# Running maxima of layer 2's gated attention: transposed rows of eight tiles and two selector products in place of a diagonal and one product

### What does this kernel compute?

```python
# layer 2 attention of x (32 sequences, 64 tokens, 128 wide; NH = 8 heads of 16), q = layernorm(x), k = v = ctx
gate_in = jnp.concatenate([q, k, v], axis=-1)
ig = jnp.transpose(gate_in @ igate_w.T + igate_b, (0, 2, 1))
fg = jnp.transpose(gate_in @ fgate_w.T + fgate_b, (0, 2, 1))
...
log_f_cum = jnp.cumsum(jax.nn.log_sigmoid(fg), axis=-1)
log_fg_mat = log_f_cum[:, :, :, None] - log_f_cum[:, :, None, :]
log_D = jnp.where(ltr, log_fg_mat + ig[:, :, None, :], -jnp.inf)
max_log_D = jnp.max(log_D, axis=-1, keepdims=True)
D = jnp.exp(log_D - max_log_D)
qk = jnp.einsum('bhsd,bhtd->bhst', qh, kh) / jnp.sqrt(jnp.float32(dh))
C = qk * D
normalizer = jnp.maximum(jnp.abs(jnp.sum(C, axis=-1, keepdims=True)), jnp.exp(-max_log_D))
h = jnp.einsum('bhst,bhtd->bhsd', C / (normalizer + EPS_BACKEND), vh)
# then a norm of each head's 16 numbers, times norm_w; x = x + tanh(g_xattn[2]) * that
```

### What was edited?

The running maxima are no longer laid on a diagonal for each tile. The transposed rows are kept in the order of a tile within its group of eight and a head, with two groups side by side, which four products of 64 by 64 with the identity do in place of one transpose. The scanned maxima are split into a rounded part and the rest; each is multiplied once for each group by a negated 0/1 mask of heads (`nh8`), by VectorE and by GpSimd. ScalarE makes eight selectors (`sel`) at the start of the part. In the loop two products in fp32r, with the tile's selector as weights, spread the two parts over the rows. The negated maxima for the normaliser are taken directly from the bank.

```diff
...
 SPLIT_PACK = {"sgate0": "sh0", "sup0": "sh0", "gate0": "ga0", "upp0": "up0", "down0": "dn0"}
 
 H2, HD2 = 8, 16
+NT2 = P // (2 * H2)
 
 
 E3, F3 = 8, 256
...
     "p2": [("wq1", D), ("wc1", D), ("wkrep1", 64), ("wv1", HD1), ("iota128", P), ("batch64", 1), ("hm8", 8)],
     "p3": [("w1", HID), ("w2", CH * D), ("conv1", 3 * HID), ("convb1", HID)],
     "p4": [("wgh2", 16), ("wgk2", 16), ("wgv2", 16), ("bg2", 16), ("norm2", D), ("triu2", P), ("same2", P),
-           ("i64", 64), ("hm16", 4), ("neg2", 64)],
+           ("nh8", H2), ("hm16", 4), ("neg2", 64)],
     "p5": [("wg2", HID), ("wu2", HID), ("wd2", CH * D)],
     "p6": [("wq3", D), ("wk3", D), ("wv3", D), ("wp3", D), ("bq3", 1), ("bk3", 1), ("bv3", D), ("bp3", D)],
     "p7": [("router3", E3), ("iota8", E3), ("before", P), ("tile_starts", NT), ("iota23", R3), ("token", NT), ("spare", R3)],
...
 
     k.ctx = ctx.enter_context(k.nc.sbuf_tensor("ctx", [P, NT, D], k.f32))
     for pack in LATE_PACKS:
+        if pack == "p3":
+            with ExitStack() as rounded:
+                k.sel2, k.max_hi, k.max_lo = (rounded.enter_context(k.nc.sbuf_tensor(n, [P, NT2 * P], mybir.dt.float32r)) for n in ("sel2", "max_hi", "max_lo"))
         add_pack(k, ctx, pack)
     k.col["kv1"] = k.col["all_p2"][:, 2 * D:2 * D + 64 + HD1]
 
...
         return ap.rearrange("p (t h) -> p t h", t=NT)
 
     gates = room(2 * TH).rearrange("p (t g) -> p t g", t=NT)
-    lf, tmp, F, a, aT, amT, nam, nrm, mean, var = (room() for _ in range(10))
+    lf, tmp, F, a, aT, amT, am_lo, nrm, mean, var = (room() for _ in range(10))
+    am_hi = k.scoped("am_hi", [P, TH], mybir.dt.float32r)[:, :]
+    sel = k.sel2
+    max_hi, max_lo = (v[:, :].rearrange("p (g h s) -> p g h s", g=NT // NT2, h=H2) for v in (k.max_hi, k.max_lo))
+    sel_done, hi_done, lo_ready, lo_done = (k.sem(n) for n in ("sel2", "max2_hi", "max2_lo_ready", "max2_lo"))
     wkv = room(2 * H2)
     wkv_done = k.sem("gate_weights2")
     negb = k.negb
     hs = k.arena[:, 3, :].rearrange("p (j t n) -> p j t n", j=2, t=NT)
     ks = k.arena[:, 4:6, :]
-    ms = k.arena[:, 6, 0:2 * W].rearrange("p (i h s) -> p i h s", i=2, h=H2)
     qs = k.arena[:, 6, 2 * W:4 * W].rearrange("p (i j h s) -> p i j h s", i=2, j=2, h=4)
     hc = k.arena[:, 7, :].rearrange("p (t h d) -> p t h d", t=NT, h=H2)
     hn = k.h[:, :, :].rearrange("p t (h d) -> p t h d", h=H2)
...
 
     ks_zero, ks_loaded, v_done, hs_a, hs_d, gate_bank, own_s, f_neg, f_log, F_bank, F_done = (k.sem(n) for n in (
         "keys2_zero", "keys2_loaded", "values2", "queries2_act", "queries2_dve", "gate2_bank", "own2", "f_neg", "f_log", "F_bank", "F_done"))
-    aT_bank, aT_done, amT_done, am_bank, nam_done, ms_done, qs_done, B_bank, z_done, D_done = (k.sem(n) for n in (
-        "aT2_bank", "aT2", "amaxT", "amax_bank", "minus_amax", "minus_amax_diag", "queries2_blocks", "logD_bank", "logD", "D2"))
+    aT_bank, aT_done, amT_done, am_bank, qs_done, B_bank, z_done, D_done = (k.sem(n) for n in (
+        "aT2_bank", "aT2", "amaxT", "amax_bank", "queries2_blocks", "logD_bank", "logD", "D2"))
     qk_bank, C_done, o_bank, raw_done, n_arg, n_exp, hc_done, sq_done, var_done, rs_done, x_done = (k.sem(n) for n in (
         "qk2_bank", "C2", "out2_bank", "out2_raw", "norm2_arg", "norm2_exp", "centred2", "squared2", "var2", "rstd2", "x2_done"))
 
...
                     pool.wait_ge(qk_bank, t - 1)
                 G.tensor_tensor(qs[:, t % 2, :, :, :], hs[:, :, t, :][:, :, None, :].broadcast_to([P, 2, 4, S]),
                                 col["hm16"][:, None, :, None].broadcast_to([P, 2, 4, S]), ALU.mult).then_inc(qs_done, 1)
-                if t == 0:
-                    pool.wait_ge(nam_done, 1)
-                if t >= 2:
-                    pool.wait_ge(B_bank, t - 1)
-                G.tensor_tensor(ms[:, t % 2, :, :], th(nam)[:, t, :][:, :, None].broadcast_to([P, H2, S]),
-                                col["i64"][:, None, :].broadcast_to([P, H2, S]), ALU.mult).then_inc(ms_done, 1)
+                if t == 1:
+                    pool.wait_ge(lo_ready, 1)
+                    for g in range(NT // NT2):
+                        G.tensor_tensor(max_lo[:, g, :, :], am_lo[:, g * S:(g + 1) * S][:, None, :].broadcast_to([P, H2, S]),
+                                        col["nh8"][:, :, None].broadcast_to([P, H2, S]), ALU.mult).then_inc(lo_done, 1)
 
         @block.scalar
         def _(act):
+            act.wait_ge(k.loaded["p4"], 16)
+            for j in range(NT2):
+                i = nc.scalar.activation(sel[:, j * P:(j + 1) * P], col["same2"], ACT.Copy, scale=col["hm8"][:, j:j + 1])
+            i.then_inc(sel_done, 1)
             norm_scalar(k, act, 2, k.x, k.h, transposed_scalar(k, act, 1, ps[0:4]))
             act.wait_ge(k.hT_done, 2 * NQ)
             for b in range(2):
...
             own(V.tensor_tensor(th(a), ig, th(F), ALU.subtract))
             dve.sem_inc(F_done, 1)
             dve.wait_ge(aT_done, 1)
-            for b in range(2):
-                c = slice(S * b, S * (b + 1))
+            for g in range(NT // NT2):
+                c = slice(S * g, S * (g + 1))
                 i = V.tensor_tensor_scan(amT[:, c], aT[:, c], aT[:, c], -BIG, ALU.max, ALU.max)
             i.then_inc(amT_done, 1)
+            dve.wait_ge(amT_done, 1)
+            own(V.tensor_copy(am_hi, amT))
+            V.tensor_tensor(am_lo, amT, am_hi, ALU.subtract).then_inc(lo_ready, 1)
+            for g in range(NT // NT2):
+                V.tensor_tensor(max_hi[:, g, :, :], am_hi[:, g * S:(g + 1) * S][:, None, :].broadcast_to([P, H2, S]),
+                                col["nh8"][:, :, None].broadcast_to([P, H2, S]), ALU.mult).then_inc(hi_done, 1)
             dve.wait_ge(am_bank, 1)
-            V.tensor_scalar(nam, ps[7][:, 0:TH], -1.0, None, ALU.mult).then_inc(nam_done, 1)
-            dve.wait_ge(nam_done, 1)
-            V.tensor_tensor(nrm, nam, F, ALU.subtract).then_inc(n_arg, 1)
-            own(V.tensor_scalar(amT[:, 0:P], col["norm2"], k.tg[:, 2:3], None, ALU.mult))
-            gain = amT[:, 0:P]
+            V.scalar_tensor_tensor(nrm, ps[7][:, 0:TH], -1.0, F, ALU.mult, ALU.subtract).then_inc(n_arg, 1)
+            own(V.tensor_scalar(aT[:, 0:P], col["norm2"], k.tg[:, 2:3], None, ALU.mult))
+            gain = aT[:, 0:P]
 
             def wide(ap, q):
                 return th(ap)[:, q * TQ:(q + 1) * TQ, :, None].broadcast_to([P, TQ, H2, HD2])
...
             pe.wait_ge(F_done, 1)
             nc.tensor.matmul(ps[5][:, 0:TH], col["triu2"], lf, start=True, stop=True).then_inc(F_bank, 1)
             pe.wait_ge(F_done, 2)
-            nc.tensor.transpose(ps[6][:, 0:P], a, col["ident"]).then_inc(aT_bank, 1)
+
+            def turned(bank, src):
+                for b in range(2):
+                    r = slice(S * b, S * (b + 1))
+                    for g in range(NT // NT2):
+                        i = nc.tensor.matmul(bank[r, g * S:(g + 1) * S], src[r, g * S:(g + 1) * S], col["ident"][r, r], start=True, stop=True)
+                return i
+
+            turned(ps[6], a).then_inc(aT_bank, 1)
             pe.wait_ge(amT_done, 1)
-            nc.tensor.transpose(ps[7][:, 0:P], amT, col["ident"]).then_inc(am_bank, 1)
+            turned(ps[7], amT).then_inc(am_bank, 1)
+            pe.wait_ge(sel_done, 1)
             pe.wait_ge(ks_loaded, 64)
             pe.wait_ge(v_done, 3)
 
             for t in range(NT):
-                pe.wait_ge(ms_done, t + 1)
+                g, j = divmod(t, NT2)
+                if j == 0:
+                    pe.wait_ge(hi_done, g + 1)
+                    pe.wait_ge(lo_done, g + 1)
+                pe.wait_ge(qs_done, t + 1)
                 if t >= 2:
                     pe.wait_ge(z_done, t - 1)
-                nc.tensor.matmul(ps[t % 2][:, :], col["same2"], ms[:, t % 2, :, :].rearrange("p h s -> p (h s)"), start=True, stop=False)
+                for i, m in enumerate((max_hi, max_lo)):
+                    nc.tensor.matmul(ps[t % 2][:, :], sel[:, j * P:(j + 1) * P], m[:, g, :, :].rearrange("p h s -> p (h s)"), start=i == 0, stop=False)
                 nc.tensor.matmul(ps[t % 2][:, :], k.identb[:, :], negb[:, None, :].broadcast_to([P, H2, S]), start=False, stop=True).then_inc(B_bank, 1)
                 if t >= 2:
                     pe.wait_ge(C_done, t - 1)
...
         "wgv2": np.concatenate([ig[:, 2 * D:].T, fg[:, 2 * D:].T], 1),
         "bg2": rows(np.concatenate([a["L2_xattn_igate_b"], a["L2_xattn_fgate_b"]])), "norm2": rows(a["L2_xattn_norm_w"]),
         "triu2": (same & (i[:, None] <= i[None, :])).astype(f), "same2": same.astype(f),
-        "i64": (i[:, None] % S == np.arange(S)[None, :]).astype(f),
+        "nh8": -(i[:, None] % H2 == np.arange(H2)[None, :]).astype(f),
         "hm16": ((i[:, None] % 64) // HD2 == np.arange(4)[None, :]).astype(f),
         "neg2": np.where(i[:, None] % S <= np.arange(S)[None, :], f(0), f(-1e30)).astype(f),
```

### What did one profiled run look like?

One profiled execution on the slowest core, in us unless ns is written; L12 is line 12 of the kernel. 1 busy time (PEld: TensorE's weight loads), 2 busy tenths in 40 slices (PEclk: granted clock), 3 DMA queues, 4 the chain that ended last, 5 costly groups with the idle time before them and its releaser, 6 DMA issues. The chain is left out here.

```text
span 832.0 us, 10622 instructions
## 1 busy us (share of the span) xinstructions
PE 634.7 (76%) x3344; PEld 469.4 (56%) x3348; DVE 545.2 (66%) x1428; ACT 373.4 (45%) x674; POOL 346.7 (42%) x394
## 2 busy tenths in 40 slices
PE   6848969999999966999946897498614526478893
PEld 5636648888888854677643346365402415343682
DVE  5575636666666648589659676549889877663353
ACT  4564335555555524365423554434548633322230
POOL 5877026666666660001936003765130060316252
PEclk9966989999999968799967997589957657669797
DMA  9000064454344259000000000200000000001213
GB/s 342 39 2 0 1 139 130 128 126 130 126 127 127 89 199 259 2 1 1 2 0 1 1 1 1 51 1 1 1 0 0 1 1 2 1 6 61 72 39 124
DMA packets 31560, 48.53 MB, mean 58 GB/s; under 512 B 7904, under 2 KB 16224, under 8 KB 30480
## 3 DMA queue, kind: packets, MB, share of 16 engines
q1 hardware_dynamic: 30256, 45.28, 18.8%
q0 software_dynamic: 1248, 2.57, 1.0%
HBM read 42.57 MB, written 5.26 MB: 57 GB/s over the span
## 5 line engine op out<-in xcount | busy, mean ns | idle before, releaser
L502 POOL TENSOR_TENSOR act_lo<-w_dn,act_hi 128x512 fp32r<-128x512 f32 x88 | 114.0, 1295 | 99.7 <-ACT act_hi L568 99.7
L724 DVE TENSOR_TENSOR work<-bank,w_ga 128x512 f32<-128x512 f32 x88 | 60.9, 692 | 75.0 <-PE bank L332 62.2
L568 ACT CAST act_hi<-w_dn 128x512 fp32r<-128x512 f32 x88 | 54.6, 621 | 89.9 <-DVE w_dn L733 89.9
L733 DVE TENSOR_TENSOR w_dn<-bank,work 128x512 f32<-128x512 f32 x88 | 59.8, 680 | 0.0
L251 ACT ACTIVATE h<-x,shift,rstd 128x128 f32<-128x128 f32 x72 | 30.3, 483 | 58.3 <-POOL shift L242 58.3
L237 POOL TENSOR_SCALAR shift<-mv 128x4 f32<-128x4 f32 x24 | 7.0, 290 | 118.6 <-DVE mv L218 117.1
L575 ACT ACTIVATE bank<-bank 128x512 f32<-128x512 f32 x88 | 51.1, 580 | 2.8 <-PE bank L332 1.5
L1516 PE MATMUL bank<-w_p,arena 128*128 128x512 f32 x96 | 45.8, 629 | 2.0 <-ACT arena L1442 1.7
L1055 PEld LDWEIGHTS bank<-arena,work 128*128 128x128 f32 x256 | 32.3, 197 | 20.8 <-ACT work L1032 20.2
L330 PE MATMUL bank<-hT_hi,hi_gate 128*128 128x512 f32 x88 | 35.8, 407 | 6.5 <-DVE w_dn L733 5.9
L1279 PE MATMUL bank<-arena 128*128 128x512 f32 x64 | 36.3, 655 | 2.9 <-DVE arena L1168 1.5
(11 more groups left out here) (437 smaller groups left out, 1786.5 us busy)
## 6 DMA issues: line engine op xcount, KB each, us to landing
w_ga<-combine SPq DMA_DIRECT2D x32, 256.0 KB, 3.3
w_ga<-combine SPq DMA_DIRECT2D x16, 224.0 KB, 3.1
w_ga<-combine SPq DMA_DIRECT2D x16, 192.0 KB, 3.0
w_ga<-combine SPq DMA_DIRECT2D x16, 160.0 KB, 2.9
w_ga<-combine SPq DMA_DIRECT2D x16, 128.0 KB, 2.9
w_ga<-combine SPq DMA_DIRECT2D x16, 96.0 KB, 2.6
w_p<-p_dram SPq DMA_DIRECT2D x1, 1536.0 KB, 8.8
sorted_x<-zero SPq DMA_DIRECT2D x1, 1483.5 KB, 22.0
```

What stands on the lines that cost most here:

```text
L502: G.tensor_tensor(act_lo[:, i % 3, :], act3[:, i % 3, :], act_hi[:, i % 3, :], ALU.subtract).then_inc(lo_done, 1)
L568: nc.scalar.copy(act_hi[:, i % 3, :], act3[:, i % 3, :]).then_inc(hi_done, 1)
L724: V.tensor_tensor(prod[:, i % 4, :], ups[i % 3][:, :], wb[:, i % NB, :], ALU.mult).then_inc(prod_done, 1)
L733: V.tensor_tensor(act3[:, i % 3, :], gates[i % 3][:, :], prod[:, i % 4, :], ALU.mult).then_inc(act_done, 1)
```

### What were the times without the change?

| what | value |
|---|---|
| time, median of 3 runs | 832.38 us (831.9 to 833.95) |
| the profiled execution: its time | 833.95 us |
| the profiled execution: its span | 832.0 us |
| TensorE busy | 634.7 us (76%) |
| VectorE busy | 545.2 us (66%) |
| ScalarE busy | 373.4 us (45%) |
| GpSimd busy | 346.7 us (42%) |
| mean granted TensorE clock | 0.84 of full |

### Did it help?

Run time went down by 0.62%.

| what | before | changed |
|---|---|---|
| time, median of 20 runs each | 832.37 us | 827.82 us |
| ratio changed to before | | 0.9938 (95% interval 0.9923 to 0.9953) |
| the profiled execution: time / span | 833.95 / 832.0 us | 828.29 / 826.3 us |
| TensorE busy | 634.7 us | 632.1 us |
| GpSimd busy | 346.7 us | 333.1 us |

The change gained 0.5 to 0.6%: 4.6 us between the two medians, whose plain quotient is 0.9945 and lies inside the interval. In the two profiled executions the touched part is 5.7 us shorter, which is their whole difference: 0.3 us lost ahead of the loop, 6.8 us gained in it, 0.8 us lost behind it. Executions of the changed kernel spread from 823.35 to 831.37 us, so 4.6 and 5.7 us do not contradict each other.

A forecast was written before the change was run, and what follows sets the result against it. The prediction took TensorE to set the pace in the first tiles and VectorE later. It summed 2.4 + 1.8 + 2 + 2 - 1 + 0.8 - 0.3 = 7.7 us gained, giving 824.7 us, likely 821.5 to 828.5.

The forecast's parts named there:

- the terms add up to 8.2: The loop's four forecast gains: 2.4 us (tiles 2 to 6), 1.8 (first two), 2 (tiles 7 to 15), 2 (GpSimd's relief).
- 0.96 us becomes 0.48: TensorE's spreading product in each loop tile: two single-pass products 0.24 us apart replace the FP32 one, minus 0.48 us a tile.
- Tiles 2 to 6: Loop tiles at full clock with TensorE setting the pace: 0.48 us saved in each, 2.4 us in all.
- The first two tiles, at the low clock: Start of the loop: halving the pair's 2.05 us gives some 0.9 us a tile, 1.8 us.
- In tiles 7 to 15 VectorE was to decide: Later loop tiles: VectorE sets the pace, so faster products only remove some of its waiting for TensorE, taken as 2 us.
- GpSimd disturbing it: VectorE's subtraction L1737, 1214 ns against 687: GpSimd slows it; half the 0.53 us excess and like excesses go, 2 us.
- The preparation: Before the loop: extra VectorE operations and small products cost about 1 us; the bank path and negation, about 0.8 us, go.
- The eight selectors: Made by ScalarE before the loop, where it waits for the norm: 0.3 us lost.
- The forecast's way to a slower kernel: Before the first tile: rounded selector operands make VectorE, ScalarE and GpSimd collide by some 6 us, about 836 us; slower 0.03.

### Why was the prediction near, and where its terms were off?

The main cause of the gain is in two halves that need each other. TensorE spreads the maxima in 0.57 us a tile instead of 0.96, and it sets the pace of all but two of the sixteen tiles; at full clock these fell from 3.18 to 2.81 us. And GpSimd, relieved of one product a tile, slows VectorE less in its bursts, the operations that normalise four finished tiles at a time. TensorE has to wait for such a burst in two tiles, the long ones, and they fell from 5.15 to 4.26 us. From the first spreading product to the last the loop went from 52.0 to 45.2 us. Four kernels show how the halves combine:

| | GpSimd with its product each tile | GpSimd without |
|---|---|---|
| one FP32 product | 832.37 us (before); 832.73 us in the new layout, ratio to before 1.0009 | 832.22 us, 1.0004 |
| two single-pass products | 836.61 us, 1.0035 | 827.82 us, 0.9938 (the change) |

Neither half alone gains anything clear, and the faster products alone, with GpSimd's product put back in, make the kernel slower than before (1.0035, 1.0018 to 1.0053): TensorE then waits 2.45 us in each of two of VectorE's bursts, and the granted clock falls to half for the work that follows. With five useless products in each of these waits the clock stayed up, the loop took 48.0 us in place of 54.0, and 829.63 us were measured.

Point by point, with 824.7 us forecast and 827.82 us measured. The gain was 4.6 us by the medians and 5.7 us in the profiled part, where 7.7 were forecast; in the loop it was 6.8 us where the terms add up to 8.2.

- "0.96 us becomes 0.48": the mechanism was right, the size off. Two single-pass products were priced by two in a row in layer 0, 0.24 us apart; here the first follows small FP32 products, and the pair cost 0.57 us. That is 0.39 us a tile off the product and 0.37 us a tile off the period. With the bf16 product ahead of the pair the period fell further to 2.70 us. Tiles 2 to 6, counted from 0, were to give 2.4 us and gave 1.7 (15.82 to 14.12 us).
- The first two tiles, at the low clock, were to give 1.8 us: they gave 1.1 us (6.79 to 5.69 us from the first product to that of the third tile). The windows (columns: length, busy us of TensorE, its weight loads, VectorE, ScalarE, GpSimd, then the granted clock) show why, before:

```profile
545.00:547.00 2.00, 2.00 (x8) 1.27 (x7) 1.29 (x2) 0.63 (x1) 1.26 (x2) 0.96 0.00 0
```

and in the changed kernel:

```profile
545.00:547.00 2.00, 2.00 (x7) 1.41 (x6) 1.29 (x2) 0.63 (x1) 0.36 (x2) 0.69 0.00 0
```

  Between the two levels of 0.50 and 1.00, a mean of 0.96 puts the rise at about 545.2 us and a mean of 0.69 at about 546.2 us. Before, the second tile (543.40 to 546.22) ended at full clock; in the changed kernel the clock rose only as the third tile was about to begin (546.35), so both tiles ran at half clock almost whole. By these estimates the clock took from the second tile what the products gave: the first tile gained 1.2 us (3.97 to 2.79), the second lost 0.1 us (2.82 to 2.90).
- In tiles 7 to 15 VectorE was to decide: this step failed, though its size came out, which is luck. The forecast's own row of a steady tile in which TensorE never waits, 576.75 to 579.93 us, is tile 11 and spoke against it. TensorE sets the pace there too, except in the two tiles that hold a burst: with the FP32 product put back and GpSimd left light, the ordinary tiles were back at 3.18 us, while the long one stayed at 4.27. The 4.0 us gained there (29.41 to 25.39 us) are six ordinary tiles at 0.37 us, 2.2 us, and 1.8 us of GpSimd's relief in two long tiles; 2 us were forecast from the products, for another reason, and 2 us from GpSimd's relief.
- "GpSimd disturbing it": right. Before, the VectorE subtraction of two operands in SBUF took 1476 ns in the first two bursts and 692 ns in the last two, which have no GpSimd beside them. In the changed kernel it took 692 ns in all four. With GpSimd's product put back it took 1476 ns twice and 691 ns twice. The addition with one operand in PSUM took 687 and 688 ns. The Trainium skill, GPSIMD Engine Reference, section 1. Specifications, says that GpSimd shares its SBUF interfaces with VectorE, with contention for instructions with two SBUF inputs; these rows agree. The 1214 ns from which the forecast worked are a mean over three bursts, one of them undisturbed: the excess of a disturbed one was 0.78 us and not 0.53, and all of it went, not half. But only two bursts were disturbed, and each long tile shrank by 0.89 us, so it is in part luck that 1.8 us came of the 2 forecast.
- The preparation: forecast 0.5 us lost, 0.3 us measured, from other terms. The eight selectors, put at 0.3 us, cost nothing: from the part's first VectorE instruction to its last subtraction ahead of the cumulated sum it is 24.6 us before and 24.5 us in the changed kernel. Up to the scan the four small products in place of each transpose cost 0.2 us more (2.73 to 2.97), and from the scan to the first spreading product 0.1 us was lost (2.70 to 2.84).
- Not foreseen: 0.8 us lost behind the loop. TensorE waits 1.20 us for VectorE in the last burst where it waited 0.82, its granted clock is 0.65 in the mean from 590 to 592 us and 0.50 behind, and the sixteen small products of the last tile take 1.92 us where they took 1.12; VectorE then waits 0.71 us. The window of the changed kernel, and the wait of ScalarE for these products in its timeline:

```profile
590.00:592.00 2.00, 1.38 (x17) 1.25 (x18) 1.90 (x5) 1.96 (x5) 0.00 (x0) 0.65 0.00 0
```

```profile
591.93 1.92 PE L1599 MATMUL bank<-arena,work 128*64 128x34 f32 x16 [0.62 <-DVE work L1608]
...
593.89 0.54 ACT L1591 COPY raw<-bank 64x136 f32<-64x136 f32 x2 [1.55 <-PE bank L1599]
594.46 0.22 DVE L1744 SCALAR_TENSOR_TENSOR arena<-raw 128x32 f32<-128x32 f32 x1 [0.71 <-ACT raw L1591]
```

  That the longer wait brings the clock down is not shown. With one FP32 product and the light GpSimd the waits were as before (0.82 and 0.89 us), and yet the last products took 1.53 us; with both halves undone in the new layout they took 1.12. What decides in the tail stays open.

- The forecast's way to a slower kernel was a collision of the engines over the selector operands before the first tile: they do collide a little (VectorE's two products of 128x512 took 1109 ns each, GpSimd's two 1455 ns, against 692 and 1053 ns for operations of that size in the changed kernel's loop), but the loop starts only 0.3 us later. The way to a slower kernel that was near at hand was another: a longer wait of TensorE and the half clock behind it.

### What carries over to other kernels?

Making TensorE's share of a pipelined loop shorter lengthens its waits in the other engines' bursts; look at the longest wait and at the granted clock behind it before counting the gain, as with GpSimd's product kept two waits that grew from 1.7 to 2.45 us turned a gain into a loss here. Where nothing else can fill such a wait, products that nothing reads can. Read the pace tile by tile from the starts of one instruction rather than from busy shares: in the second half of the loop one tile in four was VectorE's doing, the other three TensorE's. Look at the single values behind a mean before working from it. Price a product by a row in the same surroundings, with the same kind of product ahead of it.

### What did the runs show of the hardware?

- The granted clock stood at 1.00 through waits of TensorE of up to 1.7 us in this loop, and fell to 0.50 (1.2 GHz) as the products began again behind each of two waits of 2.45 us; the first time it was low from about 566.5 to 573.3 us, estimated from the windows' means of 0.62 (566 to 568 us) and 0.84 (573 to 574 us). In the tail of the changed kernel it fell within the products that followed a wait of 1.20 us, ahead of a wait of 0.62 us. With GpSimd's product put back the clock was still 1.00 through the sixteen products behind an equal wait of 1.20 us, which took 1.12 us. So the longest wait alone doesn't decide. The Trainium skill, TensorE: Matmul & The Clock Gate, section Why this matters for your kernels, says that an idle gap between products takes TensorE back to the half clock. The rows agree, at shorter gaps than the page warns of: here 2.45 us were enough.
- Products that nothing reads, put into each of the two waits of 2.45 us (1.1 us of them), kept the clock at 1.00 through the loop and made it 6.0 us shorter (54.0 to 48.0).
- A single-pass product of 512 columns that followed small FP32 products took 0.33 us to its successor instead of 0.24, and with the bf16 product moved ahead of the pair the three products took 0.69 us in place of 0.80 (period 2.81 to 2.70 us).
